# Attention scores of a head pair: K kept twice with zeros in the other head's rows, in place of two row tiles side by side

## The chip, the cores and the metric

The kernel runs on the 8 cores of one Trainium2 chip, as one program with one part of the batch for each core and no exchange between them. The metric is the device time of the slowest core in microseconds (us). Before the change it is 2062.5 us, the median of 3 runs (2060.39 to 2063.12). About 0.2% of it (4.1 us) is what a measurement of this kernel can tell from no change.

## What is computed

One transformer layer on x of 4 x 2048 tokens by 2048 features, cut here to what matters:

```python
q = (x @ Wq.T).reshape(B, Q, 32, 64)          # 32 query heads of 64
k = (x @ Wk.T).reshape(B, Q, 8, 64)           # 8 key/value heads, each used by 4 query heads
v = (x @ Wv.T).reshape(B, Q, 8, 64)
scores = einsum('bqhd,bkhd->bhqk', q, k) / 8  # causal, within segments of 1024 tokens
out = softmax(scores) @ v
x = layernorm(x + out @ Wo.T)
x = layernorm(x + ffn(x))                     # Hadamard mix, W_up and W_gate, silu, Hadamard mix, W_down
```

A segment has 1024 tokens, so the 8192 tokens are 8 independent segments, one for each core.

## The kernel before

Everything lies transposed: features on the 128 partitions, tokens along the free dimension. A core works in this order: K and V of the first 512 tokens (L435 to L449); attention (L452 to L463); the output projection with the first layer norm and the first Hadamard mix; up and gate projections; the down projection with the second layer norm. Each engine runs a program of its own, written out by hand, and semaphores tie them together.

**Heads.** The rows of Wq are permuted so that a tile of 128 query rows holds two heads, with the key head 2g in rows 0 to 63 and the key head 2g+1 in rows 64 to 127. K has the same layout: `kbuf`, 4 tiles of 128 rows by 1024 tokens. A head has only 64 features, so a score matmul contracts over 64 rows. `scores(n)` (L402) issues two of them, for the upper and the lower half of the partitions, each with 64 rows of K as weights, 64 rows of q as the moving operand, and a PSUM bank of its own.

**Steps.** A group is a pair of heads (p, 16 of them) and a half of the queries (h); `group_order` alternates them. A step is one block of 128 keys of a group: 4 steps for h = 0, 8 for h = 1, 192 in all. Of the 512 query columns only those from `first_col` on are computed: 96 steps have 512 columns, and 32 each have 384, 256 and 128. In step n TensorE runs `scores(n)`, then "fills", then `values(n-2)`:

- the fills (L398) are matmuls of the projections, 128x128 weights by 512 columns, dealt out to the steps by `fill_plan`, mostly 2 to 4 for one step; only step 182 has none;
- `values` (L427, L430) multiplies the exponentials by V, two heads side by side, each with 64 weight columns, and then by ones, in the same form, for the sums of the softmax.

ScalarE takes the exponential of both score banks at once (L645) after `pe_s`. VectorE multiplies diagonal blocks by a triangular mask (L764), copies finished projections out of PSUM (`take`, L743: q at L750, K at L752, V at L754), and drains the values of a finished group (L771). VectorE works strictly in the order of its program, in which `take` of step n stands before `mask(n-2)`; `values(n-2)` on TensorE waits for that mask.

**The start.** GpSimd issues the loads of x, Wk, Wv and the first four tiles of Wq (L908 to L920), then two small memsets (L921, L922), then it waits for a finished q projection before it loads the next tile of Wq (L905). VectorE copies the first half of K to `kbuf` in four casts (L741); TensorE waits for all four (L452) before it goes on with the first q projection. The second half of K comes out of four jobs `("k", m, 1)`, with one cast each.

Of the kernel before, what the change touches and what calls it, by code (L numbers as in the profile page):

```python
# [7 lines left out]
BF16 = mybir.dt.bfloat16  # L8
# [4 lines left out]
T = 1024  # L13
# [109 lines left out]
def first_col(h, kt):  # L123
    return max(0, 128 * kt - 512 * h)
# [88 lines left out]
def build_program():  # L213
# [19 lines left out]
    def at(name, offset, cols, dt):  # L233
        assert base + offset + cols * size[dt] <= nc.sbuf_top
        return nc.alloc_sbuf_tensor_at(name, [128, cols], dt, offset=base + offset)

    KB = 1024
# [1 line left out]
    wkv = at("wkv", 0, 16 * 1024, BF16)  # L239
    wo_t = [at(f"wo{m}", 4 * KB * m, 2048, BF16) for m in range(16)]  # L240
    att = at("att", 64 * KB, 16 * T, BF16)
    kbuf = at("kbuf", 96 * KB, 4 * T, BF16)
    vbuf = at("vbuf", 104 * KB, 64 * 64, BF16)
    e_t = [at(f"e{k}", (120 + 2 * k if k < 4 else 182 + 2 * (k - 4)) * KB, 1024, BF16) for k in range(NE)]
    xbuf = at("xbuf", 128 * KB, 16 * T, BF16)
    wq_t = [at(f"wq{k}", (160 + 4 * k) * KB, 2048, BF16) for k in range(WQ)]
# [45 lines left out]
    bank = [ps[:, 512 * b:512 * b + 512] for b in range(8)]  # L292
    pF = [bank[0], bank[1]]
    pX = [bank[2], bank[3]]
    pS = ps[:, 2048:4096].rearrange("p (k a n) -> p k a n", k=2, a=2)
# [5 lines left out]
    def sem(name):  # L301
        return es.enter_context(nc.semaphore(name))
# [25 lines left out]
    ve_scl, ve_k, ve_f, ve_mask, ve_dr = sem("ve_scl"), sem("ve_k"), sem("ve_f"), sem("ve_mask"), sem("ve_dr")  # L328
# [7 lines left out]
    gp_ones, gp_rb, gp_sub = sem("gp_ones"), sem("gp_rb"), sem("gp_sub")  # L336

    xb = xbuf.rearrange("p (t n) -> p t n", t=16)
    wkv3 = wkv.rearrange("p (k n) -> p k n", k=16)
    k3 = kbuf.rearrange("p (t n) -> p t n", t=4)  # L340
    v4 = vbuf.rearrange("p (t g n) -> p t g n", t=8, g=8)
    v3 = vbuf.rearrange("p (t n) -> p t n", t=8)
    e3 = [e.rearrange("p (a n) -> p a n", a=2) for e in e_t]
# [27 lines left out]
    def q_slot(gi):  # L371
        return q_t[Q_NO[("q",) + GROUPS[gi]] % NQ]


    def tensor_program(t):
# [26 lines left out]
        def scores(n):  # L402
            gi, kt = STEPS[n]
            p, h = GROUPS[gi]
            c0 = first_col(h, kt)
            if kt == 0:
                t.wait_ge(ve_f, JOB_AT[("q", p, h)] + 1)
            if n >= 2:
                t.wait_ge(sc_e, n - 1)
            for a in range(2):  # L410
                i = t.matmul(pS[:, n % 2, a, c0:512], k3[64 * a:64 * a + 64, p // 4, kt * 128:kt * 128 + 128],  # L411
                             q_slot(gi)[64 * a:64 * a + 64, c0:512], start=True, stop=True)
            i.then_inc(pe_s, 1)

        def values(n):
# [20 lines left out]
        for c in range(8):  # L436
            t.wait_ge(xa_in[c], 16)
            t.wait_ge(kv_in[c], 16)
            for k in (2 * c, 2 * c + 1):
                for nb in range(4):  # L440
                    i = t.matmul(bank[nb], wkv3[:, k, nb * 128:nb * 128 + 128], xb[:, k, 0:512],
                                 start=(k == 0), stop=(k == 15))
                    if k == 15:
                        i.then_inc(pe_kv0, 1)
                for kt in range(4):
                    i = t.matmul(bank[4 + kt], xb[:, k, kt * 128:kt * 128 + 128], wkv3[:, k, 512:1024],
                                 start=(k == 0), stop=(k == 15))
# [5 lines left out]
        for k in range(16):  # L453
            job(0, k)
        t.wait_ge(sc_v, 4)
        t.wait_ge(gp_ones, 2)
        for n in range(NS + 2):
            if n < NS:
                scores(n)
                for j, k in FILLS[n]:  # L460
                    job(j, k)
            if n >= 2:
                values(n - 2)  # L463
# [124 lines left out]
        for d, (m, half) in enumerate(DN_SEQ):  # L588
# [12 lines left out]
            for v in range(64):  # L601
# [3 lines left out]
                if d == 0 and v % 2 == 0:  # L605
                    j = v // 2
# [6 lines left out]
                if d == 1 and v % 2 == 0 and v < 60:  # L613
                    mix64(1, v // 2 + 2)
                mm = t.matmul(pU[d % 2], w93[at_d % SLOTS][:, v % 16, :], z3[half][:, v, :],  # L615
                              start=(v == 0), stop=(v == 63))
# [115 lines left out]
    def vector_program(v):  # L732
# [5 lines left out]
        v.tensor_scalar(out=cu_eff, in0=cu_eff, scalar1=C2, scalar2=None, op0=ALU.mult).then_inc(ve_scl, 1)  # L738
        for nb in range(4):
            v.wait_ge(pe_kv0, nb + 1)  # L740
            v.tensor_copy(out=k3[:, nb, 0:512], in_=bank[nb]).then_inc(ve_k, 1)  # L741

        def take(j):  # L743
            kind, m, h = JOBS[j]
            v.wait_ge(pe_f, j + 1)
            if kind == "q":
                gi = GROUP_AT[(m, h)]
                if gi >= NQ:
                    v.wait_ge(pe_s, LAST[gi - NQ] + 1)
                v.tensor_copy(out=q_slot(gi)[:, :], in_=pF[j % 2]).then_inc(ve_f, 1)  # L750
            elif kind == "k":
                v.tensor_copy(out=k3[:, m, 512:1024], in_=pF[j % 2]).then_inc(ve_f, 1)  # L752
            elif kind == "v":
                v.tensor_copy(out=v3[:, m, :], in_=pF[j % 2]).then_inc(ve_f, 1)  # L754
            else:
                if m % 4 == 0:
                    v.wait_ge(xr_in[h][m // 4], 16)
                v.tensor_tensor(out=r3[h][:, m, :], in0=pF[j % 2], in1=r3[h][:, m, :], op=ALU.add).then_inc(ve_f, 1)
# [14 lines left out]
        def apply(gi):  # L773
# [4 lines left out]
                            in1=rec_t[gi % 2][:, :], op=ALU.mult).then_inc(ve_att, 1)  # L778

        take(0)  # L780
        for n in range(NS + 6):
            if n < NS:
                for j, k in FILLS[n]:
                    if k == 15:
                        take(j)
            for gi in range(32):
                if LAST[gi] + 5 == n:
                    apply(gi)
            if 2 <= n < NS + 2:
                if on_diagonal(n - 2):  # L790
                    mask(n - 2)
                if n - 2 == LAST[STEPS[n - 2][0]]:
                    drain(STEPS[n - 2][0])
        for j, k in REST:
            if k == 15:
                take(j)
# [105 lines left out]
    def gpsimd_program(g):  # L902
# [6 lines left out]
        for c in range(8):  # L909
            g.dma_start(out=xb[:, 2 * c:2 * c + 2, 0:512], in_=xk[:, 2 * c:2 * c + 2, 0:512]).then_inc(xa_in[c], 16)  # L910
            g.dma_start(out=wkv3[:, 2 * c:2 * c + 2, :],
                        in_=dwkv.rearrange("k p n -> p k n")[:, 2 * c:2 * c + 2, :]).then_inc(kv_in[c], 16)
# [7 lines left out]
        load_q(3)  # L920
        g.memset(ones128, 1.0).then_inc(gp_ones, 1)  # L921
        g.memset(eps[:, :], float(EPS)).then_inc(gp_ones, 1)  # L922

        next_q, next_o = WQ, 0
        order_o = list(range(8, 16)) + list(range(8))
        for gi in range(32):
# [3 lines left out]
            if gi >= 6 and next_o < 16 and (next_o < 8 or DONE_AT[LAST_KV] <= LAST[gi] + 1):  # L930
                if next_o == 8:
                    g.wait_ge(pe_f, LAST_KV + 1)
                m = order_o[next_o]
# [110 lines left out]
    with nc.Block() as block:  # L1044
        block.tensor(tensor_program)
        block.scalar(scalar_program)
        block.vector(vector_program)
        block.gpsimd(gpsimd_program)
        block.sync(sync_program)
# [16 lines left out]
```

## Time and profile before

| | |
|---|---|
| median of 3 runs | 2062.5 us |
| the profiled execution | 2061.45 us |
| its span, first to last instruction, slowest core (core 1) | 2059.9 us |
| spans of the 8 cores | 2044.5 to 2059.9 us |
| mean granted TensorE clock of core 1 | 0.976 of full speed |
| TensorE matmuls busy | 1895.5 us (92%) |
| VectorE, ScalarE, GpSimd busy | 395.0, 463.1, 201.4 us |

The profiled execution's own time is 1.55 us above its span and 1.05 us below the median of the runs. Times in the rows are microseconds from the start of the span, durations of one instruction are nanoseconds where the view says mean ns. PE is TensorE's matmul, PEld its weight load, DVE is VectorE, ACT ScalarE, POOL GpSimd. Matmuls are pipelined, so the duration of one (some 380 ns at 512 columns) is longer than the distance between two.

### The profile page before, as it was taken

The numbers are of one execution on the slowest core, as the hardware profiler recorded it, in microseconds if no ns is written. First come the engines' busy times: TensorE is split into PE (matmuls) and PEld (weight loads), VectorE is DVE, ScalarE is ACT, GpSimd is POOL, SyncE is SP. The second block draws the span as 40 slices with busy tenths as digits, with TensorE's granted clock in tenths as the row PEclk, the third lists the DMA queues.
The fourth block names the chain that finished last, engine by engine and source line by source line (L and its number), as shares of the span: only waits on it lengthen the run. The fifth ranks groups of instructions, "written<-read, shape, count | busy, mean of one in ns | idle before, by whom it ended". The sixth has DMA issues, their size and how long they took to land.

```text
span 2059.9 us, 24724 instructions; the slowest of 8 cores (2044.5 to 2059.9 us)
## 1 busy us (share of the span) xinstructions
PE 1895.5 (92%) x9024; PEld 803.1 (39%) x9024; DVE 395.0 (19%) x620; ACT 463.1 (22%) x671; POOL 201.4 (10%) x322
## 2 busy tenths in 40 slices
PE   6898988995867999999999999999998999999994
PEld 2322222242322444444444444444443444444441
DVE  0222322216251111111111111111125100000008
ACT  0255656511222111111111111111124000000001
POOL 3001000016140100000000000000000000000000
PEclk9999999997988999999999999999999999999997
DMA  9414550315455967676776766767790444454434
GB/s 147 72 32 67 88 79 15 119 46 86 88 80 99 142 80 92 88 99 92 91 93 90 99 91 90 95 92 95 92 110 6 81 77 76 90 93 83 79 62 164
DMA packets 82547, 178.03 MB, mean 86 GB/s; under 512 B 9568, under 2 KB 42464, under 8 KB 82432
## 3 DMA queue, kind: packets, MB, share of 16 engines
q0 software_dynamic: 40032, 130.29, 45.3%
q1 hardware_dynamic: 42400, 46.16, 11.0%
q8 instruction: 78, 1.28, 0.3%
q14 instruction: 37, 0.30, 0.1%
HBM read 273.01 MB, written 12.58 MB: 139 GB/s over the span
## 4 chain that ended last, share of the span: by engine, by line
PE 82%; DMA 6%; DVE 4%; issue 4%; POOL 2%; ACT 1%; DVEq 0%; SPq 0%; ACTq 0%; POOLq 0%
PE ps L539 21%; PE ps L553 21%; PE ps L615 19%; PE ps L398 10%; DMA zin<-zst 4%; PE ps L427 3%; DMA wq<-wq 2%; PE ps L411 2%; DVE zmix L854 2%; PE ps L430 2%; PE ps L523 1%; POOL r L951 1%; PE ps L569 1%; DVE yt L882 1%; DVE e L764 1%
## 5 line engine op out<-in xcount | busy, mean ns | idle before, releaser
L539 PE MATMUL ps<-xm,wslot 128*128 128x512 bf16 x2048 | 469.1, 381 | 1.2 <-DVE xm L825 1.2
L553 PE MATMUL ps<-xm,wslot 128*128 128x512 bf16 x2048 | 469.0, 381 | 0.0
L615 PE MATMUL ps<-zmix,wslot 128*128 128x512 bf16 x2048 | 457.0, 379 | 1.1 <-DVE zmix L854 1.1
L539 PEld LDWEIGHTS ps<-xm,wslot 128*128 128x128 bf16 x2048 | 201.2, 98 | 245.6 <-issue 7.1
L553 PEld LDWEIGHTS ps<-xm,wslot 128*128 128x128 bf16 x2048 | 201.3, 98 | 243.7 <-issue 4.7
L615 PEld LDWEIGHTS ps<-zmix,wslot 128*128 128x128 bf16 x2048 | 200.1, 98 | 243.3 <-issue 2.0
L849 DVE SCALAR_TENSOR_TENSOR hact<-ps,fmisc,silu 128x512 bf16<-128x512 f32 x128 | 96.1, 751 | 808.1 <-ACT silu L704 808.1
L645 ACT ACTIVATE e<-ps 128x1024 bf16<-128x1024 f32 x192 | 154.2, 808 | 141.7 <-PE ps L411 141.4
L704 ACT ACTIVATE silu<-ps,fmisc 128x512 f32<-128x512 f32 x128 | 88.0, 687 | 351.7 <-PE ps L553 351.7
L690 ACT CAST zt<-ps 128x512 bf16<-128x512 f32 x128 | 75.0, 586 | 369.0 <-PE ps L523 369.0
L398 PE MATMUL ps<-xbuf,wq 128*128 128x512 bf16 x512 | 140.4, 385 | 3.7 <-DMA wq<-wq 2.3
L398 PE MATMUL ps<-att,wo 128*128 128x512 bf16 x512 | 127.8, 395 | 0.0
L722 ACT ACTIVATE sqt<-res 128x512 bf16<-128x512 bf16 x32 | 20.1, 630 | 404.8 <-DVE res L860 404.8
L427 PE MATMUL ps<-e,vbuf 128*64 128x512 bf16 (+3 forms) x384 | 67.9, 346 | 38.3 <-DVE e L764 35.5
L860 DVE SCALAR_TENSOR_TENSOR res<-ps,fmisc,x2t 128x512 bf16<-128x512 f32 x32 | 24.0, 750 | 379.5 <-PE ps L615 379.4
L961 POOL DMA_DIRECT2D wslot<-wg x68 | 36.1, 531 | 619.5 <-PE ps L539 606.6
L961 POOL DMA_DIRECT2D wslot<-wd x64 | 33.8, 529 | 464.8 <-PE ps L615 423.1
L398 PEld LDWEIGHTS ps<-att,wo 128*128 128x128 bf16 x512 | 50.9, 101 | 64.9 <-issue 11.3
L427 PEld LDWEIGHTS ps<-e,vbuf 128*64 128x64 bf16 x384 | 22.8, 106 | 119.5 <-issue 119.4
L411 PE MATMUL ps<-q,kbuf 64*128 64x512 bf16 (+3 forms) x384 | 64.8, 334 | 0.9 <-DVE q L750 0.9
L430 PE MATMUL ps<-e,cst 128*64 128x512 bf16 (+3 forms) x384 | 64.7, 326 | 0.0
L398 PEld LDWEIGHTS ps<-xbuf,wq 128*128 128x128 bf16 x512 | 37.6, 98 | 55.4 <-issue 27.7
(81 smaller groups left out, 893.6 us busy)
## 6 DMA issues: line engine op xcount, KB each, us to landing
wslot<-wu POOLq DMA_DIRECT2D x68, 512.0 KB, 10.7
wslot<-wg POOLq DMA_DIRECT2D x68, 512.0 KB, 8.4
wslot<-wd POOLq DMA_DIRECT2D x64, 512.0 KB, 5.6
zmix<-zt SPq DMA_DIRECT2D x256, 64.0 KB, 8.4
wq<-wq POOLq DMA_DIRECT2D x16, 512.0 KB, 7.2
wo<-wo POOLq DMA_DIRECT2D x16, 512.0 KB, 11.0
r<-x SPq DMA_DIRECT2D x8, 1024.0 KB, 11.1
y<-yt SPq DMA_DIRECT2D x32, 256.0 KB, 2.5
```

The costliest lines, as they stand in the source:

```text
L398: i = t.matmul(pF[j % 2], w, x, start=(k == 0), stop=(k == 15))
L411: i = t.matmul(pS[:, n % 2, a, c0:512], k3[64 * a:64 * a + 64, p // 4, kt * 128:kt * 128 + 128], q_slot(gi)[64 * a:64 * a + 64, c0:512], s ...
L427: t.matmul(pX[0][64 * a:64 * a + 64, c0:512], v4[:, kt, 2 * (p // 4) + a, :], e3[n % NE][:, a, c0:512], start=(kt == 0), stop=(kt == 4 * h ...
L430: i = t.matmul(pX[1][64 * a:64 * a + 64, c0:512], ones128[:, 0:64], e3[n % NE][:, a, c0:512], start=(kt == 0), stop=(kt == 4 * h + 3))
L539: mm = t.matmul(pU[i % 2], w93[at_u % SLOTS][:, k, :], xm3[half][:, k, :], start=(k == 0), stop=(k == 15))
L553: mm = t.matmul(pG[i % 2], w93[at_g % SLOTS][:, k, :], xm3[half][:, k, :], start=(k == 0), stop=(k == 15))
L615: mm = t.matmul(pU[d % 2], w93[at_d % SLOTS][:, v % 16, :], z3[half][:, v, :], start=(v == 0), stop=(v == 63))
L645: s.activation(out=e3[n % NE][:, :, c0:512], in_=pS[:, n % 2, :, c0:512], func=AF.Exp, scale=0.125).then_inc(sc_e, 1)
L690: s.copy(out=z_t[i % 2][:, :], in_=pZ[i % 2]).then_inc(sc_z, 1)
L704: s.activation(out=silu_t[i % 2][:, :], in_=pG[i % 2], func=AF.Silu, scale=wsg64[:, m:m + 1]).then_inc(sc_silu, 1)
L849: v.scalar_tensor_tensor(out=h_t[i % 2][:, :], in0=pU[i % 2], scalar=cu_eff[:, m:m + 1], in1=silu_t[i % 2][:, :], op0=ALU.mult, op1=ALU.mu ...
L961: g.dma_start(out=ring9[n % SLOTS][:, :], in_=later[n][0]).then_inc(ring_in[n % SLOTS], 16)
```

## The change

K is kept twice. `kbuf` doubles from 8 to 16 KB for each partition: the first copy has the upper head's rows and zeros in rows 64 to 127, the second has zeros in rows 0 to 63 and the lower head's rows. `vbuf` moves 8 KB up, into free space. Each of the two score matmuls of a step now takes all 128 rows of one K copy as weights and all 128 rows of q as the moving operand; the zeros cancel the other head. The zeros are written by two memsets of GpSimd at the start, and each cast of K becomes two casts of 64 partitions.

```diff
-    kbuf = at("kbuf", 96 * KB, 4 * T, BF16)
-    vbuf = at("vbuf", 104 * KB, 64 * 64, BF16)
+    kbuf = at("kbuf", 96 * KB, 2 * 4 * T, BF16)
+    vbuf = at("vbuf", 112 * KB, 64 * 64, BF16)
...
-    k3 = kbuf.rearrange("p (t n) -> p t n", t=4)
+    k4 = kbuf.rearrange("p (a t n) -> p a t n", a=2, t=4)
...
             for a in range(2):
-                i = t.matmul(pS[:, n % 2, a, c0:512], k3[64 * a:64 * a + 64, p // 4, kt * 128:kt * 128 + 128],
-                             q_slot(gi)[64 * a:64 * a + 64, c0:512], start=True, stop=True)
+                i = t.matmul(pS[:, n % 2, a, c0:512], k4[:, a, p // 4, kt * 128:kt * 128 + 128],
+                             q_slot(gi)[:, c0:512], start=True, stop=True)
...
-        t.wait_ge(gp_ones, 2)
+        t.wait_ge(gp_ones, 4)
...
-            v.tensor_copy(out=k3[:, nb, 0:512], in_=bank[nb]).then_inc(ve_k, 1)
+            v.tensor_copy(out=k4[0:64, 0, nb, 0:512], in_=bank[nb][0:64, :])
+            v.tensor_copy(out=k4[64:128, 1, nb, 0:512], in_=bank[nb][64:128, :]).then_inc(ve_k, 1)
...
-                v.tensor_copy(out=k3[:, m, 512:1024], in_=pF[j % 2]).then_inc(ve_f, 1)
+                v.tensor_copy(out=k4[0:64, 0, m, 512:1024], in_=pF[j % 2][0:64, :])
+                v.tensor_copy(out=k4[64:128, 1, m, 512:1024], in_=pF[j % 2][64:128, :]).then_inc(ve_f, 1)
...
         g.memset(eps[:, :], float(EPS)).then_inc(gp_ones, 1)
+        g.wait_ge(gp_ones, 2)
+        g.memset(kbuf[64:128, 0:4 * T], 0.0).then_inc(gp_ones, 1)
+        g.wait_ge(gp_ones, 3)
+        g.memset(kbuf[0:64, 4 * T:8 * T], 0.0).then_inc(gp_ones, 1)
```

## Rows read from the trace of the kernel before

**Rows 1.** The page, part 4: the chain that ended last, by line.
```profile
PE ps L539 21%; PE ps L553 21%; PE ps L615 19%; PE ps L398 10%; DMA zin<-zst 4%; PE ps L427 3%; DMA wq<-wq 2%; PE ps L411 2%; DVE zmix L854 2%; PE ps L430 2%; PE ps L523 1%; POOL r L951 1%; PE ps L569 1%; DVE yt L882 1%; DVE e L764 1%
```
**Rows 2.** Windows of core 1, attention: length, busy time (count) of each engine, PEclk, DMA.
```profile
58.00:404.00 346.00, 305.23 (x1808) 96.98 (x1808) 98.64 (x231) 188.58 (x254) 14.86 (x28) 1.00 0.36 62
```
**Rows 3.** Groups of L411: all forms, the 512-column form alone, its weight loads.
```profile
L411 PE MATMUL ps<-q,kbuf 64*128 64x512 bf16 (+3 forms) x384 | 64.8, 334 | 0.9 <-DVE q L750 0.9
...
L411 PE MATMUL ps<-q,kbuf 64*128 64x512 bf16 x192 | 37.6, 389 | 0.9 <-DVE q L750 0.9
...
L411 PEld LDWEIGHTS ps<-q,kbuf 64*128 64x128 bf16 x384 | 18.4, 93 | 60.5 <-issue 57.7
```
**Rows 4.** Timeline, TensorE, a step of 512 columns and the next one's scores.
```profile
197.07 0.39 PE L411 MATMUL ps<-q,kbuf 64*128 64x512 bf16 x2
197.40 0.82 PE L398 MATMUL ps<-xbuf,wq 128*128 128x512 bf16 x3
198.15 0.41 PE L427 MATMUL ps<-e,vbuf 128*64 128x512 bf16 x2
198.39 0.38 PE L430 MATMUL ps<-e,cst 128*64 128x512 bf16 x2
198.70 0.34 PE L411 MATMUL ps<-q,kbuf 64*128 64x384 bf16 x2
```
**Rows 5.** Timeline, TensorE: scores of 128 columns; values followed by a projection.
```profile
187.50 0.23 PE L411 MATMUL ps<-q,kbuf 64*128 64x128 bf16 x2
187.66 1.25 PE L398 MATMUL ps<-xbuf,wq 128*128 128x512 bf16 x5
...
404.13 0.22 PE L430 MATMUL ps<-e,cst 128*64 128x128 bf16 x2
404.29 1.04 PE L398 MATMUL ps<-att,wo 128*128 128x512 bf16 x4
```
**Rows 6.** Timeline, the start of attention: K casts, TensorE, the wait for Wq.
```profile
50.80 2.48 DVE L741 CAST kbuf<-ps 128x512 bf16<-128x512 f32 x4 [37.38 <-PE ps L441]
...
53.55 3.61 PE L398 MATMUL ps<-xbuf,wq 128*128 128x512 bf16 x16 [1.34 <-DVE kbuf L741]
...
64.75 1.89 PE L398 MATMUL ps<-xbuf,wq 128*128 128x512 bf16 x8 [2.32 <-DMA wq<-wq]
```
**Rows 7.** Timeline and window of an earlier gap of TensorE and its clock.
```profile
33.28 1.87 PE L441 MATMUL ps<-xbuf,wkv 128*128 128x512 bf16 x4 [2.23 <-DMA wkv<-wkv]
...
33.28:36.63 3.35, 3.35 (x8) 1.17 (x9) 0.00 (x0) 0.00 (x0) 0.00 (x0) 0.50 1.09 172
```
**Rows 8.** Timeline, the first K cast inside attention.
```profile
74.28 0.69 DVE L752 CAST kbuf<-ps 128x512 bf16<-128x512 f32 x1 [4.60 <-PE ps L398]
...
75.32 0.35 PE L427 MATMUL ps<-e,vbuf 128*64 128x384 bf16 x2 [0.28 <-DVE e L764]
```
**Rows 9.** Waits between 53 and 408 us: total, times, longest.
```profile
POOL wq L906 <- PE ps L398: 289.7, 12, 80.3
ACT e L645 <- PE ps L411: 141.4, 142, 5.2
...
PE ps L427 <- DVE e L764: 35.5, 44, 1.2
```
**Rows 10.** Timeline: two of those waits, behind a q cast and behind a drain.
```profile
183.01 0.69 DVE L750 CAST q<-ps 128x512 bf16<-128x512 f32 x1 [4.29 <-PE ps L398]
...
184.05 0.30 PE L427 MATMUL ps<-e,vbuf 128*64 128x256 bf16 x2 [1.21 <-DVE e L764]
...
185.65 0.28 PE L411 MATMUL ps<-q,kbuf 64*128 64x256 bf16 x2
...
185.90 0.69 DVE L771 COPY xa<-ps 128x512 f32<-128x512 f32 x1 [1.79 <-PE ps L430]
...
186.94 0.41 PE L427 MATMUL ps<-e,vbuf 128*64 128x512 bf16 x2 [0.48 <-DVE e L764]
```
**Rows 11.** Timeline, the memset of ones.
```profile
17.82 0.40 POOL L921 MEMSET cst<- 128x128 bf16 x1
```

## The prediction

> **What bounds the kernel now.** I read first the chain that ended last, because it says whether TensorE's time is the kernel's time. It is: the nine lines of TensorE listed there add up to 80% of the chain, 61% of it the feed-forward lines L539, L553 and L615, which the change doesn't touch [rows 1]. The change sits in attention, so the second view is the window of that stretch: 346 us for 192 steps, 1.80 us for one, TensorE busy for 305 us of it at full clock, VectorE 99, ScalarE 189 [rows 2]. TensorE is the bound there too, and what it doesn't fill is mostly one wait. The third view is therefore the list of waits: TensorE waits 35.5 us in 44 places for VectorE's masks, nothing in the list waits for the exponentials on TensorE's side, and ScalarE itself waits 141 us for scores [rows 9]. The fourth view, the timeline, shows what a step of TensorE is made of, and that decides the case.
>
> After attention come the output projection and the stretch bound by the small transfers to zin, and GpSimd's work on r [rows 1]. All of that starts from what attention delivers, so a shift at about 404 us passes through to the end one to one.
>
> **What a step costs before.** Fills follow each other at 0.215 us: 16 of them span 3.61 us with the last one's 0.38 [rows 6], (3.61 - 0.38) / 15; that is 512 columns at 0.42 ns, full clock. Scores of 512 columns start at 197.07 and the first fill at 197.40, 0.33 us later, although two matmuls of 512 columns were issued in it [rows 4]. Two in series would need 0.43 us, so the two row tiles do run side by side: 0.215 us of columns and 0.11 us more. With 128 columns the distance is 0.16 us [rows 5], 0.054 of columns and again 0.11. So 0.11 us is a fixed price of something, whatever the width.
>
> The same price stands wherever the form of tile changes: the third fill starts at 197.40 + 2 x 0.215 = 197.83 and the values at 198.15, 0.32 later; ones to scores 198.39 to 198.70, 0.31 [rows 4]. Values to ones, with no change of form, take 0.24. And values followed by a full 128x128 projection, with no row tile anywhere, still pay it: 404.13 to 404.29 for 128 columns, 0.054 + 0.11 [rows 5]. A step before thus has three changes of form (values to scores, scores to fills, fills to values), each 0.11 us.
>
> The Trainium skill has this as a rule: TensorEngine Tiling (Array Packing), Key Properties, says that a change of tiling mode, unlike one of tile, drains the engine; this trace agrees, at 0.11 us a change. The same page's Theoretical Speedup speaks against the change: up to 2x for a contraction of 64 rows. By that alone, with nothing given back for the drain, the sum below would have 31 us for the scores in place of 10; the row of 197.07 shows 0.33 us against 0.43, a factor of 1.3 and not 2, since the change of form eats the rest.
>
> **The scores after.** Both score matmuls have the fills' form. The change of form between scores and fills goes (all steps but one have fills), the one between values and scores stays, as the row at 404.29 shows. The second matmul now runs after the first. For a step: 512 columns +0.215 - 0.11 = +0.105; 384 columns +0.162 - 0.11 = +0.052; 256 columns +0.108 - 0.11 = 0; 128 columns +0.054 - 0.11 = -0.056. The 512 form has 192 matmuls, 96 steps, and the three others share 192 [rows 3], 32 steps each: 96 x 0.105 + 32 x (0.052 + 0 - 0.056) = 10.1 - 0.1 = **+10 us**.
>
> The weight loads: 384 before and after. A second load of 128 rows lies under the first matmul when that has 256 or more columns (0.108 us against 0.093 for a load [rows 3]). With 128 columns a matmul takes 0.054, so as much as 0.04 us may show, at most twice in each of 32 steps: 0 to +2.5 us. The loads of before take 0.093 each but visibly overlap (384 in 18.4 us busy is 0.048 each), so I take 0 and keep 2.5 for the range.
>
> **The first K casts.** Four become eight. No row has a cast of 64 partitions; the nearest is the cast of 128 by 512, four in 2.48 us, and one alone takes 0.69 [rows 8], so 0.60 from one to the next [rows 6]. The bounds are half of it (if partitions counted) and all of it; since matmuls of 64 and 128 rows last the same (0.389 [rows 3] and 0.38 [rows 4]), I take all: 4 x 0.60 = 2.4 us (1.2 at the low bound). TensorE waits for all of them: its gap, from 52.21 (53.55 - 1.34) to 53.55, grows from 1.34 to 3.74 us. Behind it stand the first q projection and with it everything.
>
> What that gap does to the clock: after a gap of 2.23 us the granted clock was 0.50 (1.2 GHz) for 3.35 us in which 8 matmuls ran [rows 7]; after 2.32 us it stayed at 2.4 GHz, 8 matmuls in 1.89 us [rows 6]. A gap of 3.74 us is longer than either, so I take the fall: 3.35 - 8 x 0.215 = +1.6 us.
>
> This isn't all lost. TensorE waited 2.32 us for Wq at 64.75, a transfer that was issued long before and isn't tied to it [rows 6]; it was ready at 62.43. Now it comes there at 62.43 + 2.4 + 1.6 + 0.16 (the first two steps' scores) = 66.6, 1.9 us after the weights. **+1.9 us**; +0.2 if the clock holds, 0 if in addition the casts are cheap.
>
> **The later K casts.** The first stands right before a mask that TensorE waits for: L752 at 74.28, values at 75.32 after 0.28 us of idling [rows 8]. One more cast, **+0.6 us**. The other three fall into steps whose values need no mask (kt 2 or less of an h = 1 group), so VectorE is merely 0.6 us later with nobody waiting: 0, and 3 x 0.6 = 1.8 if that cover is not there.
>
> **The zeros.** GpSimd's memset of 128 columns takes 0.40 us, at 17.82 us [rows 11]. One of 4096 columns costs between that, if size were free, and 4096 x 0.40 / 128 = 12.8 us; two, from 18.3 us on, end at 44 us at the latest. TensorE asks for them after 53 us, VectorE doesn't touch those rows, and GpSimd waits for a q projection for as long as 80 us anyway [rows 9]. Hidden: 0; nothing else is queued behind them, as the first loads were all issued ahead. The move of vbuf costs nothing.
>
> **What the waits give back.** The mask waits have two origins. Behind a q cast (183.01, then 184.05 [rows 10]) the chain begins with the step's last fill, after its scores; later scores move the chain with them and nothing is absorbed. Behind a drain (185.90, then 186.94) it begins with the values before the scores, so the extra time is absorbed; but there the scores between are mostly of 256 columns (185.65), where there is no extra. If all 44 absorbed 0.105 us it would be 4.6 us; I take **-0.5 us**. The exponential starts one matmul (0.215 us) later after the start of its scores, 0.11 later against the rest of the step. It is used two steps on, 3.6 us away, and takes 1.0 us (189 / 192, with the reciprocals in it, [rows 2]): 0.
>
> **Sum.** 10.0 + 1.9 + 0.6 - 0.5 = +12.0 us. On the profiled execution's own time, 2061.45, that is 2073.5; this execution is 1.05 us under the median of the runs, on which it is **2074.5 us**, +0.6%.
>
> **The rivals.**
>
> *The scores' serial time comes in full* (chance 0.08). The 0.11 us between scores and fills would belong not to the form but to whatever follows scores (two banks, a semaphore at the end), and stay. For it: the price is equal everywhere, so its cause isn't isolated. Against: values to ones, and fill to fill, don't pay it. Price: 191 x 0.11 = +21, 2095 us.
>
> *The exponentials become the last wait* (0.08). For it: they start later, and at the end of each of 32 groups ScalarE has two more activations ahead of them; against: no wait for them on TensorE now, 141 us of idling on ScalarE [rows 9]. Price: 0.11 us in each of 32 to 192 steps less what overlaps, +3 to +20 on my sum, 2078 to 2094.
>
> *Faster* (0.04). The change of form from values to scores would also go, because it is the row tile, not the column tile, that is expensive to enter. Then 192 x 0.11 = 21 us more are saved and the sum is -9: 2053 us. It decides from 0.063 us on: if that change costs less than half of what it costs now, the sum is under zero. Against it stands the row at 404.29.
>
> *No change that can be told* (0.04). VectorE's waits would swallow the extra. They would have to take 8 of the 12 us; all 44 at full size take 4.6, and then the clock holding as well gives 2069 only. So it needs an unseen gain of 3 us, as a fall of the clock inside attention that the denser TensorE work avoids.
>
> *My forecast* has 0.76.
>
> **Range.** Low: 4.1 us more absorbed and the clock holding (1.7) gives 2068.7. High: weight loads +2.5, other K casts +1.8, another fall of the clock +1.6 gives 2080.4, and the milder half of the exponentials' rival takes it to 2084. So 2068.5 to 2084 us. Faster by more than 0.2% (under 2058.4 us) 0.04, within 0.2% 0.04, slower 0.92.
>
> **What would show it.** L411 with the form 128x128 and twice as much distance: scores to fills 0.43 us at 512 columns, 0.11 at 128; values to scores still 0.31. The attention window some 10 us longer. Eight K casts of some 0.68 us, and TensorE at half clock right after a gap of 3.7 us; no wait for Wq. One wait at about 77 us grown by 0.6. Two memsets that end before 45 us. The rest of the chain shifted. I am wrong in the main step if scores to fills is 0.54 (nothing given back) or values to scores falls under 0.25.

## The result

The changed kernel takes 2073.3 us (median of four executions, 2070.0 to 2075.1) against 2062.5 us before; the ratio, run against run, is 1.0061, 95% interval 1.0037 to 1.0084. It is slower by 0.6%, 11 us; 2074.5 us was forecast. The profiled execution took 2073.53 us with a span of 2072.0 us on core 2, its slowest (spans of 2061.8 to 2072.0 us). Executions in which the cores of one die were slowed down beside the others are left out of all times, ratios and means here, and the slowed cores of a profile are not used.

The spans of the eight cores differ by 10 us and more in one execution, most of it from the stretch of small transfers behind 460 us, where the clock falls and rises. So the place of the loss is read from two events before that stretch, on all eight cores: the first scores, and the last matmul of the softmax sums. The third number is what is left of the span behind the latter. Medians over the eight cores of the profiled execution, in us:

| kernel | first scores | last sums | between | rest of the span |
|---|---|---|---|---|
| before | 57.8 | 403.6 | 345.8 | 1650.5 |
| after | 62.4 | 415.7 | 353.8 | 1653.0 |

Attention ends 12.1 us later. The rest of the span varies from core to core by 12 us before (1643.1 to 1655.8) and 9 after, so its 2.5 us more can't be told from nothing here. The page of after shows the larger part of the scores (part 4, the chain by line; then groups of part 5):

```profile
PE ps L554 21%; PE ps L540 21%; PE ps L616 19%; PE ps L399 10%; DMA zin<-zst 4%; PE ps L412 4%; PE ps L428 3%; DMA wkv<-wkv 2%; DVE zmix L857 2%; PE ps L431 1%; PE ps L524 1%; POOL r L958 1%; PE ps L570 1%; DVE yt L885 1%; DVE e L767 1%
...
L412 PE MATMUL ps<-q,kbuf 128*128 128x512 bf16 (+3 forms) x372 | 93.1, 329 | 2.5 <-issue 1.4
```

Lines have moved by one to three: L412 are the scores, L428 values, L431 sums, L399 projections. The scores' share of the chain is 4% where it was 2% [rows 1], and their busy time 93.1 us where it was 64.8 [rows 3] (12 of the 384 matmuls have no record in this trace). The chain has lost its wait for Wq.

The step, in the timeline of TensorE of after:

```profile
193.39 0.28 PE L412 MATMUL ps<-q,kbuf 128*128 128x128 bf16 x2
193.51 1.24 PE L399 MATMUL ps<-xbuf,wq 128*128 128x512 bf16 x5
...
202.60 0.41 PE L428 MATMUL ps<-e,vbuf 128*64 128x512 bf16 x2
202.84 0.38 PE L431 MATMUL ps<-e,cst 128*64 128x512 bf16 x2
203.15 0.60 PE L412 MATMUL ps<-q,kbuf 128*128 128x512 bf16 x2
203.60 0.81 PE L399 MATMUL ps<-xbuf,wq 128*128 128x512 bf16 x3
204.34 0.41 PE L428 MATMUL ps<-e,vbuf 128*64 128x512 bf16 x2
204.58 0.38 PE L431 MATMUL ps<-e,cst 128*64 128x512 bf16 x2
204.89 0.50 PE L412 MATMUL ps<-q,kbuf 128*128 128x384 bf16 x2
```

Scores to fills took 0.33 us [rows 4] and take 0.45 (203.15 to 203.60; 0.44 to 0.45 elsewhere), two matmuls of 0.215 in series and nothing for a change of form. Sums to scores still take 0.31. The step from scores to scores, three fills in it, is 1.74 us where it was 1.63. At 128 columns scores to fills is 0.12 against 0.16 [rows 5].

The start (timeline of core 2, then windows of it: length, busy time and count of PE, PEld, DVE, ACT, POOL, granted clock, DMA):

```profile
51.06 0.68 DVE L742 CAST kbuf<-ps 64x512 bf16<-64x512 f32 x1 [37.68 <-PE ps L442]
...
55.32 0.68 DVE L742 CAST kbuf<-ps 64x512 bf16<-64x512 f32 x1
56.02 0.69 DVE L743 CAST kbuf<-ps 64x512 bf16<-64x512 f32 x1
56.97 5.13 PE L399 MATMUL ps<-xbuf,wq 128*128 128x512 bf16 x16 [4.51 <-DVE kbuf L743]
62.20 0.69 DVE L752 CAST q<-ps 128x512 bf16<-128x512 f32 x1 [5.49 <-PE ps L399]
63.04 0.59 PE L412 MATMUL ps<-q,kbuf 128*128 128x512 bf16 x2 [0.94 <-DVE q L752]
```

```profile
57.00:60.40 3.40, 3.40 (x9) 1.24 (x10) 0.00 (x0) 0.00 (x0) 0.00 (x0) 0.55 1.09 182
60.40:63.00 2.60, 1.70 (x8) 0.58 (x6) 0.69 (x1) 0.00 (x0) 0.00 (x0) 1.00 1.11 160
```

TensorE's gap is 4.51 us where it was 1.34 [rows 6], and the 16 matmuls behind it take 5.13 us where they took 3.61: the granted clock is at 0.5 for most of the first 3.4 us. All eight cores show such a stretch at 1.2 GHz around these casts, of 3.4 or 6.8 us; core 2 loses least by it, the 16 matmuls take 5.13 to 6.44 us on the eight cores, 5.5 in the median. The first K cast inside attention and the zeros, from the timeline and from the groups:

```profile
76.62 0.68 DVE L754 CAST kbuf<-ps 64x512 bf16<-64x512 f32 x1 [4.54 <-PE ps L399]
77.32 0.69 DVE L755 CAST kbuf<-ps 64x512 bf16<-64x512 f32 x1
78.04 0.29 DVE L767 TENSOR_TENSOR e<-e,cst 128x256 bf16<-128x256 bf16 x1
78.48 0.35 PE L428 MATMUL ps<-e,vbuf 128*64 128x384 bf16 x2 [1.10 <-DVE e L767]
```

```profile
L927 POOL MEMSET kbuf<- 64x4096 bf16 x1 | 3.5, 3506 | 0.1
L929 POOL MEMSET kbuf<- 64x4096 bf16 x1 | 3.5, 3505 | 0.1
```

The mask wait there grew from 0.28 us [rows 8] to 1.10. The other waits of TensorE in attention are nearly what they were: for masks 36.8 us in 44 places with this one, against 35.5 in 44 [rows 9].

### The profile page after: what moved, and what is told of

Read it like the earlier page. It is cut to its first block, busy times and chain, and to the rows that moved or that the text cites. A ratio compares the mean times of both kernels' runs of the same rounds, so it can differ in the third digit from the quotient of the medians.

```text
span 2072.0 us, 24557 instructions; the slowest of 8 cores (2061.8 to 2072.0 us)
## 1 busy us (share of the span) xinstructions
PE 1898.2 (92%) x8845; PEld 820.5 (40%) x9024; DVE 401.2 (19%) x628; ACT 463.1 (22%) x671; POOL 208.4 (10%) x324
## 4 chain that ended last, share of the span: by engine, by line
PE 82%; DMA 6%; DVE 5%; issue 4%; POOL 2%; ACT 1%; DVEq 0%; ACTq 0%; SPq 0%; POOLq 0%
PE ps L554 21%; PE ps L540 21%; PE ps L616 19%; PE ps L399 10%; DMA zin<-zst 4%; PE ps L412 4%; PE ps L428 3%; DMA wkv<-wkv 2%; DVE zmix L857 2%; PE ps L431 1%; PE ps L524 1%; POOL r L958 1%; PE ps L570 1%; DVE yt L885 1%; DVE e L767 1%
## 5 line engine op out<-in xcount | busy, mean ns | idle before, releaser
L705 ACT ACTIVATE silu<-ps,fmisc 128x512 f32<-128x512 f32 x128 | 88.0, 687 | 353.8 <-PE ps L554 348.0
L399 PE MATMUL ps<-xbuf,wq 128*128 128x512 bf16 x494 | 137.0, 385 | 5.4 <-DVE kbuf L743 4.5
L399 PE MATMUL ps<-att,wo 128*128 128x512 bf16 x500 | 127.5, 398 | 0.6
L428 PE MATMUL ps<-e,vbuf 128*64 128x512 bf16 (+3 forms) x384 | 67.9, 347 | 38.7 <-DVE e L767 36.8
L412 PE MATMUL ps<-q,kbuf 128*128 128x512 bf16 (+3 forms) x372 | 93.1, 329 | 2.5 <-issue 1.4
L399 PEld LDWEIGHTS ps<-att,wo 128*128 128x128 bf16 x512 | 52.0, 102 | 65.7 <-issue 11.6
L428 PEld LDWEIGHTS ps<-e,vbuf 128*64 128x64 bf16 x384 | 22.7, 106 | 120.2 <-issue 120.1
L399 PEld LDWEIGHTS ps<-xbuf,wq 128*128 128x128 bf16 x512 | 49.4, 99 | 51.9 <-issue 7.7
L431 PE MATMUL ps<-e,cst 128*64 128x512 bf16 (+3 forms) x384 | 64.7, 327 | 0.0
## 6 DMA issues: line engine op xcount, KB each, us to landing
wo<-wo POOLq DMA_DIRECT2D x16, 512.0 KB, 10.8
```

The costliest lines, as they stand in the source:

```text
L399: i = t.matmul(pF[j % 2], w, x, start=(k == 0), stop=(k == 15))
L412: i = t.matmul(pS[:, n % 2, a, c0:512], k4[:, a, p // 4, kt * 128:kt * 128 + 128], q_slot(gi)[:, c0:512], start=True, stop=True)
L428: t.matmul(pX[0][64 * a:64 * a + 64, c0:512], v4[:, kt, 2 * (p // 4) + a, :], e3[n % NE][:, a, c0:512], start=(kt == 0), stop=(kt == 4 * h ...
L431: i = t.matmul(pX[1][64 * a:64 * a + 64, c0:512], ones128[:, 0:64], e3[n % NE][:, a, c0:512], start=(kt == 0), stop=(kt == 4 * h + 3))
L705: s.activation(out=silu_t[i % 2][:, :], in_=pG[i % 2], func=AF.Silu, scale=wsg64[:, m:m + 1]).then_inc(sc_silu, 1)
```

## The experiments

The theory (T) is that of the prediction: column time in series costs 0.215 us a matmul, each change of the tile's form costs 0.11 us and one of three goes, and the start adds the casts and a fall of the clock. Rival one is that the whole loss is at the start and in the casts; rival two, that the 0.11 us isn't the form's but belongs to pairs of matmuls into two banks, or to their semaphores.

### Row tiles on the doubled K

```diff
-                i = t.matmul(pS[:, n % 2, a, c0:512], k4[:, a, p // 4, kt * 128:kt * 128 + 128],
-                             q_slot(gi)[:, c0:512], start=True, stop=True)
+                i = t.matmul(pS[:, n % 2, a, c0:512], k4[64 * a:64 * a + 64, a, p // 4, kt * 128:kt * 128 + 128],
+                             q_slot(gi)[64 * a:64 * a + 64, c0:512], start=True, stop=True)
```

> The changed kernel with one thing undone: each score matmul takes 64 rows of its K copy and 64 rows of q again (row tiles side by side). The doubled K, the zeros, the eight casts and the late start stay. Output as the reference. Theory (the scores' form carries the loss: +0.215 us a matmul, -0.11 us a change of form): scores of 512 columns to first fill back to 0.33 us, the stretch from the first scores to the projection behind the last values falls from 354.0 us to 344 to 345, the start (first scores at 63.0 us, 58.1 before) stays, time 2064 us, 2 above before. Rival (the copies, casts, zeros and the clock at the start carry it): 2070 us or more, the stretch at 350 or more.

Measured: ratio to before 1.0038 (1.0025 to 1.0052), 2066.7 against 2059.1 us (before, measured beside it). First scores at 62.6, last sums at 406.4, 344.7 between (medians). The start is that of the changed kernel, attention that of the kernel before; scores to fills 0.32 again:

```profile
198.32 0.39 PE L412 MATMUL ps<-q,kbuf 64*128 64x512 bf16 x2
198.64 1.04 PE L399 MATMUL ps<-xbuf,wq 128*128 128x512 bf16 x4
```

Last sums: before 403.6, here 406.4, after 415.7. So in these traces casts, clock and copies cost 2.8 us, the form of the scores 9.3. Cores that have no stretch at half clock inside attention say the same of the form: 343.2 us between the two events here, 352.3 after, 9.1 apart. The time is 8 us above before (5 to 11), where 2 were expected: a miss. It is the time of the slowest of eight cores and carries the variation behind attention (here core 7 has 1658.8 us of it, the median 1651.0), but that isn't all. The mean span of all eight cores over all executions is 2052.3 us before, 2058.6 here and 2066.3 after: 6.2 us for the doubled K and 7.8 for the form of the scores. The form carries the larger part by either reading, 8 to 9 us; the rest is 3 us by one trace each and 6 by the times, and what makes up that difference isn't shown.

### Full-height scores alone

```diff
-                i = t.matmul(pS[:, n % 2, a, c0:512], k3[64 * a:64 * a + 64, p // 4, kt * 128:kt * 128 + 128],
-                             q_slot(gi)[64 * a:64 * a + 64, c0:512], start=True, stop=True)
+                i = t.matmul(pS[:, n % 2, a, c0:512], k3[:, p // 4, kt * 128:kt * 128 + 128],
+                             q_slot(gi)[:, c0:512], start=True, stop=True)
```

> The kernel before with only the form of the scores changed: both matmuls of a pair take all 128 rows of the single K and of q, so each adds up the scores of both heads; the separation of the heads is left out. No copies, zeros or extra casts. Theory: scores to first fill 0.43 us at 512 columns and 0.11 at 128, values to scores still 0.31, stretch 346.2 + 10 = 356 us with the wait for Wq still at 2.2 us, start as before, time 2072 us. Rival one (full serial time, nothing given back at the change of form): scores to fill 0.54 us, 2093. Rival two (the start carries it): 2063 to 2065.

Measured: ratio 1.0033 (1.0010 to 1.0055), 2067.3 us against 2059.1, where 2072 was expected. First scores 57.3, last sums 410.4, 353.2 between: 7.4 more than before, where 10 were expected, and the last sums 6.8 us later. The mean span over all executions is 8.4 us longer. The step is as forecast:

```profile
200.02 0.60 PE L411 MATMUL ps<-q,kbuf 128*128 128x512 bf16 x2
200.46 0.81 PE L398 MATMUL ps<-xbuf,wq 128*128 128x512 bf16 x3
201.20 0.41 PE L427 MATMUL ps<-e,vbuf 128*64 128x512 bf16 x2
201.44 0.38 PE L430 MATMUL ps<-e,cst 128*64 128x512 bf16 x2
201.76 0.50 PE L411 MATMUL ps<-q,kbuf 128*128 128x384 bf16 x2
```

Most of the missing 2.6 us are the clock's. In the trace of before, six of the eight cores have a stretch of 3.4 us at half clock somewhere in attention, three of them two, each of which costs some 1.5 us; here only one core has one. On cores without one, and with the wait for Wq taken off, before has 343.8 - 1.60 = 342.2 us (core 4) and 342.5 - 0.37 = 342.1 (core 2), this kernel 353.2 - 1.91 = 351.3 (core 1): +9.1 to +9.2. That is the same as the first run gave by subtraction. The absence of these falls here is seen, its cause isn't shown; it isn't the form of the scores alone, since the changed kernel has such a stretch in attention on five of eight cores, and so has the one with row tiles on the doubled K.

### The first casts in another order

```diff
         for nb in range(4):
             v.wait_ge(pe_kv0, nb + 1)
             v.tensor_copy(out=k4[0:64, 0, nb, 0:512], in_=bank[nb][0:64, :])
+        for nb in range(4):
             v.tensor_copy(out=k4[64:128, 1, nb, 0:512], in_=bank[nb][64:128, :]).then_inc(ve_k, 1)
```

> The changed kernel with the eight first casts of K in another order: the four of the upper 64 partitions, then the four of the lower. The distance between two casts is 0.71 us after the change, 0.60 before. If it is the alternation between the halves that takes the overlap away, six of the seven distances are 0.60 and the first scores come 0.7 us earlier; if it is the cast of 64 partitions or another cause, they stay at 0.71. The time doesn't move by what can be told, 2072 to 2074 us.

Measured (one execution): 2070.1 us, first scores at 61.3, 1.1 us earlier.

```profile
50.10 2.48 DVE L742 CAST kbuf<-ps 64x512 bf16<-64x512 f32 x4 [36.68 <-PE ps L442]
52.59 2.52 DVE L744 CAST kbuf<-ps 64x512 bf16<-64x512 f32 x4
55.36 5.12 PE L399 MATMUL ps<-xbuf,wq 128*128 128x512 bf16 x16 [3.85 <-DVE kbuf L744]
```

Four casts of 64 partitions take 2.48 us, exactly as four of 128 did [rows 6]. So the number of partitions makes no difference, and the 0.71 us between casts of the changed kernel comes from alternating between the halves: a cast doesn't overlap with one on the other half. The gap of 3.85 us still brings the clock down. The single time is 2 us under the range expected, which one execution can't decide.

### The first casts shared with ScalarE

```diff
+        for nb in range(4):
+            s.wait_ge(pe_kv0, nb + 1)
+            s.copy(out=k4[64:128, 1, nb, 0:512], in_=bank[nb][64:128, :]).then_inc(sc_k, 1)
...
-            v.tensor_copy(out=k4[0:64, 0, nb, 0:512], in_=bank[nb][0:64, :])
-            v.tensor_copy(out=k4[64:128, 1, nb, 0:512], in_=bank[nb][64:128, :]).then_inc(ve_k, 1)
+            v.tensor_copy(out=k4[0:64, 0, nb, 0:512], in_=bank[nb][0:64, :]).then_inc(ve_k, 1)
...
+        t.wait_ge(sc_k, 4)
```

> The changed kernel with the first four casts of the lower half moved to ScalarE, which is idle there; output as the reference. Theory: TensorE's gap ahead of the first q projection falls from 4.5 us to 1.5 to 2.5, its clock stays at full speed behind it, first scores near 59 us, the wait for Wq comes back with 1 to 2 us, and the time is 2 to 3 us lower than after the change, 2071 us. Rival (the start is hidden somewhere behind): no change from 2073.5.

Measured: ratio 1.0042 (1.0024 to 1.0060), 2066.9 us, where 2071 was expected. First scores 58.1, last sums 411.5: 4.2 us earlier than after, more than the 2 to 3 expected.

```profile
50.03 2.48 DVE L747 CAST kbuf<-ps 64x512 bf16<-64x512 f32 x4 [36.65 <-PE ps L443]
...
51.31 2.04 ACT L630 CAST kbuf<-ps 64x512 bf16<-64x512 f32 x4
...
53.59 5.30 PE L400 MATMUL ps<-xbuf,wq 128*128 128x512 bf16 x16 [2.16 <-ACT kbuf L630]
```

The gap is 2.16 us. The clock stays at 2.4 GHz behind it on seven cores; on this one (core 3, 5.30 us for 16 matmuls) it falls all the same. So a gap of some 2 us may or may not bring the fall, which agrees with [rows 6, 7], and "its clock stays" was said too firmly. The time's interval overlaps that of after; the gain is shown by the last sums, and the mean span over all executions agrees with it (2062.3 us against 2066.3).

### Values in the fills' form

V is stored as V of the even head, 64 ones, V of the odd head; one 128x128 matmul gives the values and the sums of a head. First on the kernel before, with its row tiles:

```diff
-            for a in range(2):
-                t.matmul(pX[0][64 * a:64 * a + 64, c0:512], v4[:, kt, 2 * (p // 4) + a, :], e3[n % NE][:, a, c0:512],
...
-                i = t.matmul(pX[1][64 * a:64 * a + 64, c0:512], ones128[:, 0:64], e3[n % NE][:, a, c0:512],
+            for a in range(2):
+                i = t.matmul(pX[a][:, c0:512], v4[:, kt, p // 4, 64 * a:64 * a + 128], e3[n % NE][:, a, c0:512],
...
-            s.activation(out=rec[:, :], in_=pX[1], func=AF.Ln).then_inc(sc_ln, 1)
+            s.activation(out=rec[0:64, :], in_=pX[0][64:128, :], func=AF.Ln).then_inc(sc_ln, 1)
+            s.activation(out=rec[64:128, :], in_=pX[1][0:64, :], func=AF.Ln).then_inc(sc_ln, 1)
...
-            v.tensor_copy(out=xa_t[gi % 2][:, :], in_=pX[0]).then_inc(ve_dr, 1)
+            v.tensor_copy(out=xa_t[gi % 2][0:64, :], in_=pX[0][0:64, :]).then_inc(ve_dr, 1)
+            v.tensor_copy(out=xa_t[gi % 2][64:128, :], in_=pX[1][64:128, :]).then_inc(ve_dr, 1)
```

> The kernel before (row tiles for the scores) with the values in the fills' form: V is stored as V of the even head, ones, V of the odd head, 192 columns for a pair, so that one 128x128 matmul gives a head's values and its softmax sums; two matmuls of a step, one after the other, in place of two pairs of 64-column tiles, the same column time. A group's end needs two logarithms and two drain copies in place of one each, with the sums moved to the other half of the partitions. Output as the reference. Theory (0.11 us at each change of form of the tile, whatever the instruction): fills to values goes to 0.22, two changes a step remain, 192 x 0.11 = 21 us less, of which the longer drains take back 5 to 14; stretch of attention 331 to 338 us against 345.8, time 2048 to 2055. Rival (the 0.11 us belongs to pairs of matmuls into two banks or to their semaphores, not to the form): no gain, 2068 to 2077.

Then the same edit on the changed kernel, so that every matmul of attention has one form:

> The changed kernel with the values in the fills' form as well (as in the run before this one): no change of form is left in attention. Output as the reference. Theory: against the changed kernel 2 x 192 x 0.11 = 42 us less, of which the longer drains take back 5 to 14; stretch 317 to 325 us against 353.8, time 2037 to 2045, and now faster than the kernel before. Every matmul of a step starts one column time after the last. Rival: no gain, 2078 to 2088.

And with the shared casts in addition:

> The run before this one together with the shared first casts of K (ScalarE takes the lower half). Theory: the start gives 3 us more, 2034 to 2042. Rival: at the start the loads of Wq or x become the wait, and nothing more is gained.

| kernel | ratio to before (95%) | first scores | last sums | between |
|---|---|---|---|---|
| square values, row-tiled scores | 1.0047 (1.0031 to 1.0063) | 58.0 | 414.2 | 354.7 |
| square values, full-height scores | 1.0041 (1.0020 to 1.0062) | 63.6 | 408.1 | 344.6 |
| the same, casts shared | 1.0021 (1.0010 to 1.0033) | 59.6 | 406.9 | 347.2 |

The times are 2070.6, 2066.0 and 2064.4 us: all three missed the ranges expected, by 16 to 22 us. In the third the earlier start is partly given back inside attention, where the wait for Wq returns. The price of a form is nevertheless what T says. The step with all forms alike (the second of the three kernels, core 5):

```profile
198.71 0.59 PE L430 MATMUL ps<-e,vbuf 128*128 128x512 bf16 x2
199.14 0.59 PE L414 MATMUL ps<-q,kbuf 128*128 128x512 bf16 x2
199.57 0.81 PE L401 MATMUL ps<-xbuf,wq 128*128 128x512 bf16 x3
200.22 0.59 PE L430 MATMUL ps<-e,vbuf 128*128 128x512 bf16 x2
200.65 0.49 PE L414 MATMUL ps<-q,kbuf 128*128 128x384 bf16 x2
```

Seven matmuls in 1.51 us, 0.215 each and nothing between them, although values and scores are still pairs into two banks with a semaphore at the end. Rival two has fallen. In the first kernel, values to row-tiled scores still pay:

```profile
202.19 0.59 PE L429 MATMUL ps<-e,vbuf 128*128 128x512 bf16 x2
202.72 0.39 PE L413 MATMUL ps<-q,kbuf 64*128 64x512 bf16 x2
203.04 0.82 PE L400 MATMUL ps<-xbuf,wq 128*128 128x512 bf16 x3
203.70 0.59 PE L429 MATMUL ps<-e,vbuf 128*128 128x512 bf16 x2
```

0.53 = 0.43 + 0.10 before the scores, 0.32 after them, and 0.66 = 3 x 0.22 from fills to values, where it was 0.75 [rows 4].

What went wrong with the size is read from the waits (the second kernel, then the first: us, times, longest):

```profile
PE ps L430 <- DVE e L768: 49.8, 44, 1.7
...
PE ps L430 <- ACT rec L636: 7.5, 8, 1.3
PE ps L430 <- DVE xa L776: 6.6, 8, 0.9
```

```profile
PE ps L429 <- DVE e L765: 47.5, 44, 1.5
...
PE ps L429 <- DVE xa L773: 12.6, 14, 1.2
...
PE ps L429 <- ACT rec L635: 2.3, 2, 1.2
```

In the second kernel these are 63.9 us in 60 places, against 37.7 in the changed kernel (masks 36.8, reciprocals 0.6, others 0.3). With the second drain copy and logarithm came 26 us of waits, not 5 to 14. How much of it is their own work, and how much is only TensorE reaching the same waits sooner, no run separates. And where TensorE waits ahead of the values, the change of form in front of them is taken to lie under that wait, so that to remove it gives nothing there: 21 us for values to scores, but only (192 - 60) x 0.11 = 14.5 for fills to values. 26.2 - 35.5 = -9.3 us against after; the stretch between fell by 9.2. For the first kernel, one change: its waits for masks, drains and reciprocals are 62.4 us where they were 36.6 (35.5, 0.4 and 0.7), so +25.8 - (192 - 60) x 0.11 = +11.3; measured +8.9.

The agreement to 0.1 us is luck. Every core of the second kernel has two stretches at half clock inside attention, the changed kernel's cores none or one (352.3 and 353.8 us between, so 1.5 us each). Without them it would be 344.6 - 3.0 = 341.6 against 352.3, -10.7. For the first kernel, core 6 gives 353.2 - 2.6 (the wait for Wq) - 1.5 (one such stretch) = 349.1 against 342.1, +7.0. So the account by waits is right in its sign and within 2 and 4 us.

The first two rows also show that the better form of the scores depends on its neighbours. Between square values and fills a pair of row tiles pays two changes of form, 0.10 us in front and 0.11 behind, and takes 0.42 us at 512 columns, as much as two full-height matmuls (0.43). With square values the full-height scores are the faster, by 10 us between the two events (7.5 with the wait for Wq and the clock taken off), although with values in 64-column tiles they are the slower.

### Masks one step ahead

This starts from the waits of [rows 9, 10]: values wait for a mask that could have been done long ago, but stands behind the copy of a projection on VectorE.

```diff
+            if 1 <= n < NS + 1 and on_diagonal(n - 1):
+                mask(n - 1)
             if 2 <= n < NS + 2:
-                if on_diagonal(n - 2):
-                    mask(n - 2)
                 if n - 2 == LAST[STEPS[n - 2][0]]:
```

On the kernel before:

> The kernel before with VectorE's masks one step ahead: in step n it masks block n-1, not n-2, behind the copies of finished projections and ahead of the drain. Everything else, the row tiles too, as before. Output as the reference. Theory: the 44 waits for masks, 35.5 us, fall under 8 us; at each of them the hidden change of form (0.11 us) comes to light, 44 x 0.11 = 5 us; stretch of attention 318 to 325 us against 345.8, time 2037 to 2043. Rival (the exponentials or the drains become the last wait): stretch 335 or more, 2052 or more.

On the changed kernel:

> The same reordering of the masks on the changed kernel. The two kernels differ by the change alone, now without the waits. Theory (form price and column time): the scores cost 9 to 10.5 us more than in the run before this one, inside attention, the start 2.5 to 3 us more: time 11 to 13 us above it. Rival (the waits hid part of the change's cost or gain, as they did in the runs with the square values): under 7 or over 15.

On the kernel with one form for everything and shared casts:

> The kernel with full-height scores, square values and shared first casts of K, with the masks one step ahead too. No change of form in attention; what waits are left are the doubled drains (32 groups, up to 0.9 us each). Output as the reference. Theory: the 50.7 us of waits for masks fall to under 12, those for drains grow to 20 to 28; stretch 322 to 330, time 2038 to 2046: level with the run of the kernel before with its masks ahead, or behind it. Rival: if the drains hide as well, stretch 305 to 312 and 2024.

| kernel | time | ratio to before (95%) | first scores | last sums | between |
|---|---|---|---|---|---|
| before, masks ahead | 2031.0 | 0.9864 (0.9847 to 0.9881) | 56.9 | 375.1 | 318.8 |
| after, masks ahead | 2041.6 and 2044.4 (two runs) | 0.9922 (0.9898 to 0.9946) | 61.7 | 386.0 | 324.3 |
| one form, masks ahead | 2029.9 | 0.9856 (0.9837 to 0.9875) | 58.4 | 372.3 | 313.6 |

For the middle one the events are medians over cores 0 to 3 alone.

The waits of the first kernel, and of core 1 of the second:

```profile
PE ps L427 <- DVE e L764: 9.8, 15, 1.4
PE ps L427 <- DVE xa L771: 2.7, 7, 0.5
```

```profile
PE ps L428 <- DVE e L767: 9.5, 15, 1.1
```

Of 35.5 us of waits for masks 9.8 are left, where under 8 were expected; the stretch is shorter by 27 us, at the short end of what was expected, and the time is 6 us under the range. The comparison that matters for the change is the first row against the second. With most of the waits out of the way the change still costs 10.9 us at the last sums, 12 us in time (2043.0, the mean of its two runs, against 2031.0), within the 11 to 13 expected. Its two parts were not as expected. The first scores come 4.8 us later. Inside attention, with the wait for Wq taken off, cores 1 to 3 have 315.9 to 316.0 us and 324.3: 8.3 to 8.4, under the 9 to 10.5 expected, and 10.2 before the masks were moved (342.1 and 352.3). The waits for drains explain it: they fall from 2.7 to 0.8 us, so they absorb 2 us of the scores' longer time. The mask waits, which were the long ones, neither hid the cost nor made it.

The third kernel falls between its two expectations: 313.6 us between, 2029.9 us. Its interval overlaps that of the first, so which of the two is faster isn't settled. Both beat the kernel before by 1.4%, 28 to 30 us. Its drains still cost 16.6 us (10.2 and 6.4) and masks 21.4 us (groups after a drain among them):

```profile
PE ps L431 <- DVE e L772: 21.4, 16, 2.0
...
PE ps L431 <- DVE xa L780: 10.2, 9, 1.4
...
PE ps L431 <- ACT rec L641: 6.4, 7, 1.3
```

## Why the prediction was right, and where its sizes were off

**What bounds the kernel.** Right: TensorE, and a shift at the end of attention passes through to the end (12.1 us at the last sums, 11 us in the median, 12.6 by the ratio).

**Scores, +10.0, less 0.5 absorbed.** 9.3 us by the last sums of the row-tile run, 9.1 to 9.2 inside attention by the run with full-height scores alone, 9.5 expected; by the mean spans over all executions 7.8 and 8.4. Both ingredients were seen separately: the column time (0.45 us for two matmuls, 0.33 before) and the saved change of form (none between scores and fills, 0.31 still in front of the scores). That a change of form costs 0.10 to 0.11 us here whatever the instruction is shown by the kernels with square values, where it vanishes with the form while pairs, banks and semaphores stay.

**Weight loads, 0 to +2.5, taken as 0.** Right: 0.12 us at 128 columns where 0.11 stands for no load at all.

**First casts, +2.4, and the clock, +1.6.** The direction was right and both sizes were short. The term that was mis-sized is "4 x 0.60 = 2.4": the casts alternate between the two halves of the partitions and don't overlap, 0.71 us apart, so four more cost 5.65 - 2.48 = 3.2 us (51.06 to 56.71), and the gap is 4.51, not 3.74. The half clock cost 5.13 - 3.61 = 1.5 us on this core, as forecast, but 1.9 in the median of the eight and up to 2.8. That is 4.7 to 5.1 us; the first scores moved by 4.6 (57.8 to 62.4), and each of these medians stands for cores that are 2 to 3 us apart. Against it stands the wait for Wq, 2.0 us in the median of before's cores and now gone, so some 3 us with the first two scores; at the last sums the row-tile run shows 2.8 - 0.8 (the later cast) = 2.0, where 1.9 was forecast. Part of the 1 us between is that three cores of before had their clock fall right behind the wait for Wq (8 matmuls in 3.5 us, as on core 3, in place of 1.9), so that the total came close to the forecast although two of its terms were short.

**The later K casts, +0.6.** 0.82: one more cast at 0.70, and the mask behind it at 0.72 in place of 0.61; why the mask too starts later isn't shown.

**The zeros, 0.** Right; 3.5 us each, between the bounds of 0.4 and 12.8, and ended long before the first cast at 51 us.

**Absorption.** Taken as 0.5 us. TensorE's waits for masks, drains and reciprocals are 36.6 us before and 37.4 after, 0.8 more, which is the later cast: no absorption can be told. With the masks ahead the waits for drains absorb 2 us, more than was forecast, and the 10.9 us that are left show that the mask waits play no part in the cost.

**The rivals.** The serial time in full would have been 0.54 us from scores to fills. The exponentials: one wait of 0.2 us for them appears, no more. Faster: the change of form in front of the scores did stay, and the kernels without it show what its removal needs, namely that the values change their form as well. No change: the waits didn't absorb it.

Of the sum, +12.0 forecast, the measured parts are 9.3 + 2.0 + 0.8 = 12.1, against 12.1 at the last sums; the parts agree with this by construction, since two of them are differences. In the median of the runs it is 10.8, with an interval of 7.6 to 17.3, and by the mean spans over all executions 14.0. So the mechanism was right, and that the number is within 1.2 us is in part luck.

**Open.** Why six of eight cores of before lose the clock for 3.4 us inside attention, five of the changed kernel and only one with full-height scores alone. Why the times put 6 us on the doubled K where the last sums put 3. And whether one form everywhere beats the row tiles once the doubled drains are hidden; it wasn't tried.

## What to carry to other kernels

Two row tiles side by side halve the column time, but each change between forms of tile costs a fixed 0.11 us here, so they win only while a half of the pair is longer than the changes that they bring. Here they bring one, as the 64-column values in front keep the other in any case: 0.215 against 0.11 at 512 columns, level at 256, a loss at 128. Between two neighbours of the full form they bring two, and are level at 512 already. A change of form that lies in front of a wait seems to cost nothing, and to remove it to gain nothing; that is read from the account of the waits, no run tests it alone. Before re-forming matmuls, look at what the longest wait of the engine is queued behind: masks one step earlier gave 28 us; one form for all matmuls of attention took 9 us off the changed kernel's attention and left it behind the kernel before.

## What the runs showed that was not expected

- VectorE's casts from PSUM of 64 x 512 take 0.68 to 0.69 us each, as those of 128 x 512. In a row on the same half they are 0.60 us apart, alternating between the halves 0.70 to 0.72.
- With a second copy and logarithm at each of 32 group ends came 26 us more of waits, more than the 32 x 0.7 = 22 us that the copies take by themselves.
- A gap of TensorE of 2.16 us brought the clock down on one of eight cores of the kernel with shared casts and on three of eight of the same with square values; gaps of 3.85 and 4.51 us did on all eight. Behind the wait for Wq it fell after 1.88 us on core 7 of the kernel before with its masks ahead (8 matmuls in 3.42 us) and held after 2.62 us on core 1 of the kernel with square values and row tiles (1.89 us): in this range the length of the gap alone doesn't decide.
